# Sixteen pieces of 512 KB over four slots for the weight streams of the last attention batch

## The edit

Each stream piece is 512 KB instead of 1 MB, in four slots instead of two. A piece now serves one sum of absolute values instead of two. SyncE issues two pieces ahead of tile 0, two at tile 1, one at tile 2, three at tile 3, one at tile 4, three at tile 5, two at tile 6 and two at tile 7, where number 16 is the load of the first MLP rows. The steps behind which ScalarE sums stay as they are, and the bytes too.

```diff
-STREAM_AT = {0: (0, 1), 2: (2,), 3: (3,), 4: (4,), 5: (5,), 6: (6,), 7: (7, 8)}
+STREAMS = 16
+SLOTS = 4
+STREAM_AT = {0: (0, 1), 1: (2, 3), 2: (4,), 3: (5, 6, 7), 4: (8,), 5: (9, 10, 11), 6: (12, 13), 7: (14, 15, 16)}
 SUM_AT = {("exp", 0): (0,), ("exp", 1): (1,), ("exp", 2): (2, 3), ("y", 1, 0): (4,), ("y", 1, 1): (5,),
           ("y", 1, 2): (6,), ("diag", 3): (7, 8), ("diag", 4): (9,), ("exp", 5): (10, 11),
           ("exp", 6): (12, 13), ("exp", 7): (14, 15)}
...
-    w_stream = stage[:].rearrange("p (h n) -> p h n", h=2)
+    w_stream = stage[:].rearrange("p (h n) -> p h n", h=SLOTS)
...
-        stream_loaded = sems("stream_loaded", 2)
+        stream_loaded = sems("stream_loaded", SLOTS)
...
-            def stream(r):
-
-                if r >= 2:
-
-                    sp.wait_ge(abs_summed, 2 * (r - 1))
-                if r < SUMS:
-                    n = r % (SUMS // 2)
-                    src = w1_view[:, n, :] if r < SUMS // 2 else w2_view[:, n * KD:(n + 1) * KD, :]
-                    dst = w_stream[:, r % 2, :]
-                    if r >= SUMS // 2:
-                        dst = dst.rearrange("p (k n) -> p k n", k=KD)
-                    sp.dma_start(dst, src).then_inc(stream_loaded[r % 2], 16)
-                else:
+            def stream(n):
+
+                if n >= SLOTS:
+                    sp.wait_ge(abs_summed, n - SLOTS + 1)
+                if n == STREAMS:
+                    sp.wait_ge(abs_summed, 14)
                     x1_chunk = x1_dram.rearrange("(c t p) d -> c p t d", p=P, t=CT)
                     sp.dma_start(x1[:, 0], x1_chunk[0]).then_inc(x1_loaded[0], 16)
+                    return
+                dst = w_stream[:, n % SLOTS, :]
+                if n < STREAMS // 2:
+                    src = w1_view[:, n // 2, n % 2 * FF // 2:(n % 2 + 1) * FF // 2]
+                else:
+                    src = w2_view[:, 2 * n - STREAMS:2 * n - STREAMS + 2, :]
+                    dst = dst.rearrange("p (k n) -> p k n", k=2)
+                sp.dma_start(dst, src).then_inc(stream_loaded[n % SLOTS], 16)
...
                 for n in SUM_AT.get(behind, ()):
-                    r = n // 2
-                    act.wait_ge(stream_loaded[r % 2], (r // 2 + 1) * 16)
-                    w = w_stream[:, r % 2, n % 2 * ROUND // 2:(n % 2 + 1) * ROUND // 2]
+                    act.wait_ge(stream_loaded[n % SLOTS], (n // SLOTS + 1) * 16)
+                    w = w_stream[:, n % SLOTS, :]
                     act.activation(w, w, ACT.Abs, accum_out=abs_sum[:, n:n + 1]).then_inc(abs_summed, 1)
```

More of the change, by code:

```diff
@@ L336, in attention @@
         CONSTS = [(identity[:], ident), (mask[:, S - P:], causal), (bv_row[:], bv.partition_broadcast(P))]
-        ROUND = 2 * KD * FF // SUMS
         def wait_full(eng, b, name):
```

## The computation

```python
def _ternary(w):
    scale = jnp.maximum(jnp.mean(jnp.abs(w)), 1e-08)
    w_t = jnp.clip(jnp.round(w / scale), -1.0, 1.0)
    return w + jax.lax.stop_gradient(w_t - w)

def attention(x):                      # x is (8, 1024, 512), float32
    q, k, v = jnp.split(x @ W_qkv + b_qkv, 3, axis=-1)
    A = causal_softmax(q @ k.T / sqrt(512))
    C = w0 * v_prev + w1 * v + w2 * v_next      # v shifted by a row
    return A @ C - diag(A)[:, None] * (w2 * v_next)

def ffn(x):                            # W1 is (2048, 512), W2 (512, 2048)
    h = gelu(x @ _ternary(W1).T + b1)
    return h @ _ternary(W2).T + b2

x = layernorm(x + attention(x))
x = layernorm(x + ffn(x))
```

## Where the time went without the edit

| What | Value |
|---|---|
| Median of 3 runs | 1752.61 us (1750.46 to 1752.78) |
| The profiled execution: time, span | 1751.62 us, 1749.8 us |
| TensorE busy, share of the span | 1732.3 us, 99% |
| TensorE busy from 700 to 820 us (most of the last batch, first MLP chunk begun) | 113.64 us of 120 |
| Granted TensorE clock, mean from 760 to 770 us | 0.83 |
| Granted TensorE clock in the 10 us before and after | 1.00 and 1.00 |

### Profiler output for the unedited kernel

How to read it: one execution, slowest core, us unless ns; L and a number is a source line. 1 busy time by engine, 2 the same in 40 slices (tenths; PEclk the granted TensorE clock), 3 DMA queues, 4 the chain that set the end, 5 groups by cost and what they waited for, 6 DMA issues and landing times.

```text
span 1749.8 us, 23506 instructions
## 1 busy us (share of the span) xinstructions
PE 1732.3 (99%) x8008; PEld 1446.8 (83%) x8008; DVE 1255.2 (72%) x2409; ACT 511.5 (29%) x871; POOL 582.7 (33%) x593
## 2 busy tenths in 40 slices
PE   9999999999999999999999999999999999999998
PEld 7888888888888888878888888888888888888887
DVE  6777868676777868668976677677767776777673
ACT  4333323233333334254322222222222212221221
POOL 3645555563646455452220112011201121112110
PEclk9999999999999999999999999999999999999999
DMA  7524252443524252577012021202120212021201
GB/s 249 175 85 150 83 189 93 145 137 113 163 93 158 84 175 90 182 244 265 24 49 72 26 71 49 72 24 72 48 72 24 72 48 72 24 72 48 72 0 49
DMA packets 97474, 172.00 MB, mean 98 GB/s; under 512 B 7074, under 2 KB 23714, under 8 KB 96932
## 3 DMA queue, kind: packets, MB, share of 16 engines
q1 hardware_dynamic: 96868, 170.56, 28.9%
q10 hardware_dynamic: 576, 1.05, 0.2%
HBM read 121.25 MB, written 50.34 MB: 98 GB/s over the span
## 4 chain that ended last, share of the span: by engine, by line
PE 91%; DMA 4%; DVE 2%; SPq 1%; issue 1%; ACT 0%; POOL 0%; POOLq 0%; DVEq 0%
PE psum L496 37%; PE psum L1084 26%; PE psum L1098 26%; DMA v_rows<-v 2%; PE psum L531 2%; DMA stage<-w2T_in 1%; DMA bq_row<-bq_in 1%; PE psum L538 0%; DMA v_next<-v_rows 0%; DVE hid_lo L1229 0%; SPq L479 0%; DVE w_below L260 0%; SPq L372 0%; ACT stage L708 0%; DVE w2t L262 0%
## 5 line engine op out<-in xcount | busy, mean ns | idle before, releaser
L1098 PE MATMUL psum<-w2t,hid_hi 128*128 128x512 f32 x1024 | 398.5, 389 | 0.9 <-DVE hid_lo L1229 0.9
L1084 PE MATMUL psum<-x1T_hi,weights 128*128 128x512 f32 x1024 | 399.0, 390 | 0.0
L1084 PE MATMUL psum<-x1T_lo,weights 128*128 128x512 f32 x1024 | 398.5, 389 | 0.0
L1098 PE MATMUL psum<-w2t,hid_lo 128*128 128x512 f32 x1024 | 398.4, 389 | 0.0
L1136 ACT ACTIVATE hid<-psum,b_col 128x512 f32<-128x512 f32 x256 | 176.6, 690 | 707.2 <-PE psum L1084 707.2
L1227 DVE CAST hid_hi<-hid 128x512 fp32r<-128x512 f32 x240 | 116.6, 486 | 238.5 <-ACT hid L1136 237.6
L1098 PEld LDWEIGHTS psum<-w2t,hid_hi 128*128 128x128 f32 x1024 | 192.4, 188 | 41.4 <-issue 1.5
L1084 PEld LDWEIGHTS psum<-x1T_hi,weights 128*128 128x128 f32 x1024 | 192.1, 188 | 40.6 <-DVE weights L262 0.7
L1084 PEld LDWEIGHTS psum<-x1T_lo,weights 128*128 128x128 f32 x1024 | 192.3, 188 | 39.8
L1098 PEld LDWEIGHTS psum<-w2t,hid_lo 128*128 128x128 f32 x1024 | 192.3, 188 | 39.6
L1171 POOL TENSOR_TENSOR var_eps<-mean_var,pool_const 128x1 f32<-128x1 f32 x64 | 21.8, 340 | 561.9 <-DVE mean_var L1243 561.9
(11 more groups left out here) (111 smaller groups left out, 2750.5 us busy)
## 6 DMA issues: line engine op xcount, KB each, us to landing
stage<-xT_in SPq DMA_DIRECT2D x32, 512.0 KB, 5.2
v_rows<-v SPq DMA_DIRECT2D x64, 256.0 KB, 2.7
v_prev<-v_rows SPq DMA_DIRECT2D x64, 256.0 KB, 2.7
v_next<-v_rows SPq DMA_DIRECT2D x64, 256.0 KB, 3.0
rows<-x_in SPq DMA_DIRECT2D x64, 256.0 KB, 4.1
x_scratch<-rows SPq DMA_DIRECT2D x64, 256.0 KB, 2.0
stage<-x_scratch SPq DMA_DIRECT2D x16, 1024.0 KB, 5.4
out<-stage SPq DMA_DIRECT2D x15, 1024.0 KB, 4.2
```

Of the source, the lines that this page charges most:

```text
L1084: mm = pe.matmul(main_ps[f % 2], w1t[:, d, f * P:(f + 1) * P], part[:, u, d, :], start=(d == 0 and part is x1T_hi), stop=(d == KD - 1 and ...
L1098: mm = pe.matmul(out_ps[t], part[:, f % 4, t * P:(t + 1) * P], w2t[:, f, :], start=(f == 0 and part is hid_hi), stop=(f == KF - 1 and part ...
```

## A guess before measuring

The prediction took TensorE to bound the kernel: 1752.6 us less 5.6 us of idle and lowered clock, plus 1 us for piece 9 at tile 5, gives 1748.0 us. The range was 1745.8 to 1751.8 us.

## Timing with the edit

Run time stayed within half a per cent, down by 0.24%.

The changed kernel takes 1747.06 us (median of 13 runs, 1744.13 to 1749.91) against 1750.92 us for the kernel before in the same comparison (13 runs, 1746.50 to 1754.96). The ratio is 0.9976, 95% interval 0.9967 to 0.9984. The profiled execution took 1744.13 us, its span is 1742.2 us; it is the fastest of the 13, so its idle times are on the low side. A ratio is an estimate of its own from all runs and need not equal the quotient of the two medians.

What follows compares the result with a forecast made beforehand.

Steps and rivals of the forecast that it cites:

- TensorE as the engine that counts: Whole kernel: TensorE bounds it and idles for only a few us in the last batch, where the change acts.
- the 8 us: Stream pieces of tile 3: estimated to go out some 8 us earlier, given fewer bytes at tiles 0 and 2.
- the first split: Tile 0: 1 MB issued instead of 2, credited with tile 2's smaller amount for the some 8 us at tile 3.
- the end of the batch: Last stream piece: stays as late as before, standing behind the W1 load; no gain counted.
- Two spells of idle: Last batch, TensorE: 2.2 us yT_lo wait and 1.7 us probs wait; with 1.7 us lost to lower clock, 5.6 us.
- the sums of tile 4 then find their data: ScalarE at tile 4: with tile 3's pieces some 8 us earlier, its sums no longer wait for late pieces.
- Piece 9: Tile 5: issued only there, its sum ahead of the exponential; a 3 to 4 us wait costs TensorE about 1 us.
- The slower side: Tiles 3 and 5: three pieces each hold ScalarE 6 us or more, TensorE idles, clock falls, 1757 us; slower chance 0.08.

## Review

### Why the time came out near the forecast, and where the reasons missed

**The main cause.** The change gains because SyncE issues only 512 KB, and not 1 MB, ahead of the v store at its step for tile 2. SyncE waits for that store to land before it goes on. The wait fell from 9.5 to 5.5 us (9.2 to 4.6 in a second trace of each kernel), and the pieces behind it came 5.1 us earlier. TensorE is then idle for 2.0 us (3.4 in a second trace) in the last batch instead of 6.4 (7.0), and its clock no longer falls there. Moving one 512 KB piece from behind that store to ahead of it, with all else as changed, gave 1750.31 us, ratio 0.9996 (0.9984 to 1.0007) to the kernel before, against 0.9976 (0.9964 to 0.9988) for the change run beside it; all 12 of its runs lie above the median of that change, 1746.62 us. The gain was gone. With 512 KB pieces in four slots and all the old amounts the kernel took 1750.90 us, ratio 0.9993 (0.9978 to 1.0008), so the piece size and the slots as such gain nothing that the runs show. In these traces the store lands just behind the piece ahead of it: a 1 MB piece issued just before took 9.3 us to land and the 256 KB store 9.5 us; a 512 KB piece took 5.3 us and the store 5.5 us. The Trainium skill (page "DMA: Bandwidth & Descriptors", section "Queues, rings and completion order") says that all DMAs of SyncE share one ring on each of the 16 DMA engines, and that an engine consumes the descriptors of a ring in order. The traces agree.

That this one wait is the whole cause is not shown. The run with one piece moved also left two pieces instead of three ahead of the next v store, and no run parts the two. And in one trace of the kernel before, with a single sum moved, the 1 MB piece took only 6.1 us to land and the store 6.4 us, and the next piece went out as early as in the change (33.78 us after the first yT_hi of the batch, for 33.64), yet TensorE was idle for 5.2 us, half of that at the end of the batch behind the last piece.

**The size of the gain.** The forecast was 4.6 us, from 1752.6 to 1748.0. Measured were 1750.92 to 1747.06, or 3.9 us, and 1751.44 to 1746.62, or 4.8 us, in a second set. The starting point, a median of three runs, was 1.7 us too high. TensorE as the engine that counts, idle for a few us in the last batch, was right. That the total came so near is in part luck, as several of its steps failed: the places of the idle, the 8 us, the first split and the end of the batch, all told below.

**Two spells of idle as the term of the sum: the total held, the places did not.** The forecast added a 2.2 us wait for yT_lo, a 1.7 us wait for the exponential and 1.7 us of lower clock, as if each came back by its length. A second trace of the kernel before had 0.8 us and 4.1 us in those two places, with the clock down from 760 to 780 us. Moving the sum of absolute values that held back the last yT_hi behind it, in the kernel before, removed the first spell and left the time at 1750.41 us, ratio 1.0002 (0.9991 to 1.0014): in that run's trace the last piece then held ScalarE for 4.64 us, TensorE waited 2.6 us at the end of the batch and the clock fell there. The change removes lateness of the stream, which shows as one spell or another.

**Half of the reason for the earlier pieces failed.** The forecast credited 1 MB instead of 2 at tile 0 as well as 512 KB instead of 1 MB at tile 2. With the first split undone alone the kernel took 1744.98 us, ratio 0.9971 (0.9959 to 0.9982). The first split gives nothing that these runs show.

**Mis-sized: 8 us earlier.** The forecast had the pieces of tile 3 go out 8 us earlier. They went out 5.1 us earlier in the span (745.90 for 750.99 us), 4.1 us earlier when counted from the first yT_hi of the batch, and 2.2 us earlier by that count in the second traces. That "the sums of tile 4 then find their data" held for the sum ahead of the exponential of tile 4: ScalarE no longer waited there (0.42 us in the second trace), where it had waited 2.85 us. It failed for the first of these pieces: piece 5, which the change sends behind the store and no longer ahead of it, went out at 745.90 us, where its data had gone out at 740.20 us, and ScalarE waited 2.52 us for it ahead of the third yT_hi of the half, 3.58 us in the second trace. TensorE waited only 0.38 and 1.43 us behind that.

**Missed: the end of the batch.** The forecast left the last piece of the stream as late as it was. But the W1 load ahead of it went out 6.1 us earlier (774.09 for 780.19 us). ScalarE waited 0.85 us for the last pair instead of 2.78 us, and TensorE's wait of 0.8 us for pT_lo went away (1.5 us in the second trace of before).

**Piece 9: sized about right, read wrongly.** The forecast had 1 us of cost because piece 9 goes out only at tile 5. There it held ScalarE for 2.88 us and TensorE for 0.73 us (0.64 in the second trace). But it was no cost that stands alone. Sent at tile 4, the wait was gone, the v store of tile 4 took 6.1 us instead of 2.8, and the kernel took 1748.82 us, ratio 0.9990 (0.9978 to 1.0002). That this is slower than the change is not certain, as the intervals overlap; that it is no gain of 1 us is what the run shows.

**The slower side** of the forecast, 1757 us with ScalarE held for 6 us or more ahead of the exponential of tile 5 and a fall of TensorE's clock, did not come: ScalarE was held for 2.88 us there, no spell of TensorE's idle in either trace of the change reached 2 us, and the clock stayed at 1.00 in the last batch.

### What to carry to other kernels

When an engine issues bulk loads and small transfers that it must wait for, count the bytes it puts ahead of each small one; in this kernel their cut into pieces mattered less than which of them stood ahead of that wait. Take the waits of one trace as samples: look at a second trace before a single spell is priced, and expect that removing one spell of a late stream lets the next one show. Removing lateness at its source, here one store's wait, paid where removing one of its symptoms did not.

### What the runs showed of the hardware that was not expected

TensorE's granted clock fell to its lower level behind idle spells of 2.00, 2.21, 2.61, 3.77 and 4.09 us in these traces, each time for some microseconds (3.4 us behind the 2.21 us spell), and did not fall behind the other spells in the last batch, of which the longest was 1.80 us. So the 2.21 us spell cost more than itself: 3.4 us at half the clock are some 1.7 us more, an estimate from the mean clock of 0.83 in 10 us.

Two executions of one kernel placed their idle quite differently (2.2 and 1.7 us in one, 0.8 and 4.1 us in the other, in the same two places), although their spans differed by only 0.1 us (1749.8 and 1749.9 us).
